# Four layers of attention: weight and bias products between the first two layers reordered, output-bias products moved into the attention loop

## The diff under test

It does four things. In layers 0 and 1 the output-bias products leave the place before the second V block and go behind the scores of tile 2, ahead of the turning of tile 0, into a bank of their own; they wait for the last value remainder. The final-bias products go to layer 2, behind its last u convolution. Between layers 0 and 1 the order becomes: u weights, group mean, V block 0, group variance, V block 1, the V blocks' bias columns, u bias; the wait of the u bias on the last layer's output goes. VectorE's additions that keep the two biases move along, with semaphores of their own.

```diff
-                else:
-                    make_o_bias(l)
                 for m in range(CT):
                     mm(banks[:, VW_BANK + t, 0:C], raw[:, l, 2, m, tile(t)], raw[:, l, 3, m, :], start=m == 0, stop=m == CT - 1)
+
+            def make_v_weights_bias(l, t):
+
                 for m in range(CT):
                     ins = mm(banks[:, VW_BANK + t, C:VW], raw[:, l, 0, m, tile(t)], col(l, "bk")[:, m:m + 1].to_broadcast([P, VW - C]), start=m == 0, stop=m == CT - 1)
                 ins.then_inc(vw_made[l], 1)
...
                 pe.wait_ge(bq_wide_set, l + 1)
-                if l:
-                    pe.wait_ge(x_new[l - 1], CT + 1)
...
             def make_o_bias(l):
 
-                dst = banks[:, VW_BANK + 1, VW:]
+                pe.wait_ge(v_lo_done[l], 4)
                 for t in range(CT):
                     for m in range(CT):
-                        mm(dst[:, t:t + 1], raw[:, l, 3, m, tile(t)], col(l, "bv")[:, m:m + 1], start=m == 0, stop=m == CT - 1)
-                if l == 1:
-                    pe.wait_ge(out_w_loaded, DMA)
-                    for t in range(CT):
-                        for g in range(NG):
-                            mm(dst[:, CT + t:CT + t + 1], out_w[:, g, tile(t)], col(3, "b")[:, 2 * NG + g:2 * NG + g + 1], start=g == 0, stop=g == NG - 1)
+                        ins = mm(banks[:, O_BIAS_BANK, t:t + 1], raw[:, l, 3, m, tile(t)], col(l, "bv")[:, m:m + 1], start=m == 0, stop=m == CT - 1)
+                ins.then_inc(o_bias_made[l], 1)
+
+            def make_out_bias():
+
+                pe.wait_ge(out_w_loaded, DMA)
+                pe.wait_ge(v_lo_done[2], 1)
+                for t in range(CT):
+                    for g in range(NG):
+                        ins = mm(banks[:, VW_BANK, t:t + 1], out_w[:, g, tile(t)], col(3, "b")[:, 2 * NG + g:2 * NG + g + 1], start=g == 0, stop=g == NG - 1)
+                ins.then_inc(out_b_made, 1)
...
                 if keys[0] == 0:
+                    if ch == 0 and mt == 1 and l < 2:
+                        pe.wait_ge(o_bias_done[l], 1)
...
                         if l == 0 and k < CT:
                             make_v_weights(0, k)
+                            make_v_weights_bias(0, k)
...
                     convolve_u(l, 3)
+                    make_out_bias()
                 scores(l, 0)
...
                     scores(l, it)
+                    if l < 2 and it == 2:
+                        make_o_bias(l)
                     if it >= LAG[l]:
                         turn(l, it - LAG[l])
...
             make_u_weights(1)
-            make_u_bias(1)
             group_mean(1)
             make_v_weights(1, 0)
             group_variance(1)
             make_v_weights(1, 1)
+            for t in range(CT):
+                make_v_weights_bias(1, t)
+            make_u_bias(1)
             attend(1)
...
                 for it in range(2, NT):
                     row_maximum(l, it)
+                    if l < 2 and it == 2:
+                        keep_o_bias(l)
```

More of the change, by code:

```diff
@@ L172, in build @@
         uw_hi_done, uw_lo_done, vw_hi_done, vw_lo_done = (sems(n, 2) for n in ("uw_hi_done", "uw_lo_done", "vw_hi_done", "vw_lo_done"))
-        u_bias_done = sems("u_bias_done", 2)
+        u_bias_done, o_bias_made, o_bias_done = (sems(n, 2) for n in ("u_bias_done", "o_bias_made", "o_bias_done"))
+        out_b_made, out_b_done = sem("out_b_made"), sem("out_b_done")
         gamma_done, ob2_done = sem("gamma_done"), sem("ob2_done")
@@ L225, in build @@
         BIAS_BANK, BIAS = 6, 8
+        O_BIAS_BANK = 7
         UNITS = [("q", 0, 0), ("k", 0, 0), ("v", 0, 0), ("v", 0, 1), ("k", 0, 1), ("q", 0, 1),
@@ L460, in convolve_values @@
                     pe.wait_ge(v_lo_done[l], j2 - 1)
+                if j2 == 2 and l == 2:
+                    pe.wait_ge(out_b_done, 1)
                 w, width = (v_w, VW) if l < 2 else (v_w2, C)
@@ L1045, in split_v_weights @@
                 dve.wait_ge(vw_hi_done[l], 1)
-                keep_o_bias(l)
                 tt(v_w[1][:, :, :], banks[:, VW_BANK:VW_BANK + CT, 0:VW], v_w[0][:, :, :].bitcast(F32), ALU.subtract).then_inc(vw_lo_done[l], 1)
@@ L1054, in keep_o_bias, with keep_out_bias @@
             def keep_o_bias(l):
[L1055 to L1058, removed]
+                dve.wait_ge(o_bias_made[l], 1)
+                tt(o_b[:, l, :], banks[:, O_BIAS_BANK, 0:CT], col(l, "bp"), ALU.add).then_inc(o_bias_done[l], 1)
+            def keep_out_bias():
+                dve.wait_ge(out_b_made, 1)
+                tt(out_b[:, :], banks[:, VW_BANK, 0:CT], col(3, "b_out"), ALU.add).then_inc(out_b_done, 1)
             def split_u(l, k):
@@ L1118, in attend @@
                     split_u(l, 3)
+                    keep_out_bias()
                 row_maximum(l, 0)
```

## What the kernel has to compute

```python
h = group_norm(x, w, b)
q, k, v = conv1x1(h, wq, bq), conv1x1(h, wk, bk), conv1x1(h, wv, bv)
attn = softmax(einsum('bic,bcj->bij', q2, k2) * C ** -0.5)
out = conv1x1(einsum('bcj,bij->bci', v2, attn), wp, bp)
x = x + out
```

## The kernel as it stood

| what | before |
|---|---|
| time, median of 3 (lowest to highest) | 370.17 us (369.88 to 370.48) |
| the profiled execution's own time | 372.63 us |
| its span, slowest core | 370.8 us |
| busy: PE / DVE / ACT / POOL | 91% / 59% / 45% / 42% |
| chain that ended last: PE / DVE / DMA / ACT | 71% / 19% / 4% / 3% |
| PE busy in 94.00:100.00, granted clock there | 6.00 us, 0.78 |

### Profiler output for the unedited kernel

The page is one execution under the profiler, slowest core; times in us unless marked ns, Lnnn a source line. Parts: engine busy times, 40 slices in busy tenths (PEclk is TensorE's granted clock), DMA queues, the critical chain, the costliest instruction groups (busy, mean ns, idle before and its releaser), DMA issues.

```text
span 370.8 us, 4603 instructions; the slowest of 8 cores (365.1 to 370.8 us)
## 1 busy us (share of the span) xinstructions
PE 337.0 (91%) x1776; PEld 231.3 (62%) x1776; DVE 219.3 (59%) x361; ACT 168.3 (45%) x301; POOL 156.4 (42%) x92
## 2 busy tenths in 40 slices
PE   0599999999999999998889998679999999999994
PEld 0379878788888787876568866544444545433331
DVE  0375679753746797635993376759867777701014
ACT  1043355420343464413883314354447657578820
POOL 0120356500003565000793341764645776698920
PEclk9969999999799999999989999999999999999999
DMA  7920000000000000000000024548200000000011
GB/s 100 301 117 2 1 0 2 1 2 0 0 2 0 2 1 1 2 0 0 2 0 0 2 73 98 142 112 204 58 1 2 0 1 2 0 3 1 2 57 57
DMA packets 6438, 12.48 MB, mean 34 GB/s; under 512 B 1584, under 2 KB 1776, under 8 KB 6416
## 3 DMA queue, kind: packets, MB, share of 16 engines
q1 hardware_dynamic: 5792, 11.11, 11.4%
q10 hardware_dynamic: 432, 0.67, 1.1%
q0 software_dynamic: 192, 0.39, 0.5%
HBM read 4.80 MB, written 1.05 MB: 16 GB/s over the span
## 4 chain that ended last, share of the span: by engine, by line
PE 71%; DVE 19%; DMA 4%; ACT 3%; issue 1%; ACTq 0%; POOL 0%
PE banks L364 30%; PE banks L643 9%; PE banks L654 8%; PE banks L615 5%; PE banks L491 4%; DVE row_max L1083 4%; PE banks L661 4%; DMA small<-in_small 4%; DVE half_max L1190 4%; DVE half_max L1178 4%; PE banks L440 3%; DVE full_max L1086 2%; DVE turned L1094 2%; PE banks L681 2%; ACT probs L781 2%; PE banks L390 1%
## 5 line engine op out<-in xcount | busy, mean ns | idle before, releaser
L1178 DVE TENSOR_REDUCE half_max<-banks 128x1 f32<-128x512 f32 x96 | 59.4, 681 | 19.8 <-PE banks L615 19.8
L364 PE MATMUL banks<-turned,v_hi 128*128 128x512 f32 x192 | 60.5, 396 | 0.0
L924 POOL TENSOR_TENSOR rden<-den,neg_one 128x1 f32<-128x1 f32 x24 | 13.0, 542 | 93.3 <-ACT probs L781 93.3
L643 PE MATMUL banks<-turned 97*128 97x512 f32 x128 | 48.3, 422 | 0.3 <-ACT h L882 0.3
L926 POOL TENSOR_TENSOR probs<-probs,rden 128x1024 f32<-128x1024 f32 x24 | 45.5, 1896 | 1.9
L615 PE MATMUL banks<-turned 96*128 96x512 f32 x96 | 39.7, 418 | 2.6 <-ACT probs3b L861 1.4
L643 PEld LDWEIGHTS banks<-turned 97*128 97x128 f32 x128 | 23.2, 188 | 27.9 <-issue 11.7
L781 ACT ACTIVATE probs<-banks,bias 128x1024 f32<-128x1024 f32 x24 | 26.8, 1117 | 29.0 <-DVE bias L1087 25.4
L364 PEld LDWEIGHTS banks<-turned,v_hi 128*128 128x128 f32 x192 | 35.1, 188 | 7.4 <-issue 0.7
L1094 DVE TENSOR_TENSOR turned<-banks,turned 128x512 fp32r<-128x512 f32 x48 | 30.9, 684 | 13.8 <-ACT turned L787 13.7
L364 PE MATMUL banks<-turned,v_lo 128*128 128x512 f32 x96 | 37.5, 391 | 0.0
(11 more groups left out here) (164 smaller groups left out, 628.5 us busy)
## 6 DMA issues: line engine op xcount, KB each, us to landing
raw<-in_w SPq DMA_DIRECT2D x4, 512.0 KB, 14.8
turned<-u_lo SPq DMA_DIRECT2D x24, 64.0 KB, 2.0
turned<-v_lo SPq DMA_DIRECT2D x12, 128.0 KB, 2.3
turned<-v_hi SPq DMA_DIRECT2D x12, 128.0 KB, 2.3
turned<-u_hi SPq DMA_DIRECT2D x18, 64.0 KB, 2.0
out<-xa SPq DMA_DIRECT2D x4, 256.0 KB, 2.5
raw<-in_w SPq DMA_DIRECT2D x1, 768.0 KB, 15.0
xa<-in_x ACTq DMA_DIRECT2D x1, 512.0 KB, 10.3
```

Source lines behind the costliest of these rows:

```text
L364: ins = mm(dst, lhs[i], rhs[j], start=first and n == 0, stop=last and n == 2)
L643: mm(dst, stacks[g][1][0:ST + 1, jt // TCH, hd, tile(jt % TCH)], stacks[g][0][0:ST + 1, ch, hd, :], start=True, stop=True).then_inc(ring3_ ...
L1178: nc.vector.tensor_reduce(half_max[:, n % 2, m // NCH, m % NCH:m % NCH + 1], max_bank(c), AX_X, ALU.max).then_inc(max3_done, 1)
```

## Timing with the edit

Change in run time: -0.7%.

The changed kernel takes 368.22 us (median of 20 runs, 366.88 to 370.99) where the kernel before takes 370.53 us beside it (median of 20). The ratio is 0.993 with a 95% interval of 0.9909 to 0.9952: 0.5% to 0.9% faster, or 1.8 to 3.4 us. The ratio uses undisturbed executions only.

A forecast was written before the change was run, and what follows sets the result against it. TensorE's order was taken to bound the kernel where the change acts. Removed products (-2.7 us) and output-bias products coming back (+0.9 us) sum to -1.8 us, giving 368.4 us, range 367.0 to 369.9 us.

The forecast's parts named there:

- Removed products: Eight bias products leave TensorE's order between layers 0 and 1, 1.8 us; four leave layer 0, 0.9 us; 2.7 us removed.
- The first input: First convolution's input after the layer 0 to 1 boundary: about 1.1 us earlier, so it should not become the limit.
- The boundary term: Between layers 0 and 1: eight tiny bias products leaving TensorE's order save 1.8 us.
- Products coming back: Ahead of the first turned tile, layers 0 and 1: 1.1 us delay, 0.69 us wait absorbs part, 0.45 us left each.
- Final-bias products free in layer 2: In layer 2 the final-bias products fit in a TensorE wait of 1.55 us.
- The clock, not counted: First convolution after the boundary runs at TensorE's lower clock; avoiding that would gain about 1 us more, not counted on.
- The strongest way to a slower kernel: Lower clock in both layers' next scores, about 1.2 us each; boundary gain only 1.2 us; about 371.3 us in all.

## Review

### Why the prediction was right, and where a term was off

The forecast was 368.4 us, 1.8 us faster. Measured were 368.22 us and a ratio of 0.993 (0.9909 to 0.9952), 1.8 to 3.4 us. The boundary below is the stretch from the u weights of layer 1 to its first scores. On most cores TensorE's clock falls there from 1.00 to 0.50 for a while; where it stayed low about twice as long, that counts as two low-clock stretches.

The main cause is shown. TensorE's order limits the boundary between the first two layers, and the change takes 1.78 us of tiny bias products, of one column each, out of it while it lets the group mean go first. With one low-clock stretch in each, the boundary shrinks by 1.36 us, from 17.86 to 16.50 us. Neither half does this in the rows. With the new order alone it grew to 18.28 us, and the kernel was slower (ratio 1.0061, 1.002 to 1.0102). With only the bias products moved it was 17.42 us, because TensorE then stood still for 1.24 us until ScalarE had written the first normalised input. Alone the halves give +0.42 and -0.44 us, together -1.36 us.

The times of whole runs confirm the removal and leave the share of the order open. Averaged over the eight cores and over the runs that the ratios use, a core's span was 367.4 us before, 368.8 us with the new order alone, 365.2 us with only the products moved and 364.9 us with the whole change, all on one chip; from the scatter of the runs, each is known to within about 0.3 us. So the products moved alone bring 2.2 us of 2.5 us, and the order brings 0.3 us more, give or take 0.4 us. The rows of the one profile with the old order kept sum to about -1.6 us on the mean of its cores, clock included (-0.92 in layer 0, -1.26 at the boundary, +0.27 in each attention loop); the rest of the 2.2 us is not explained.

Step by step:

- **Removed products, 1.8 us at the boundary and 0.9 us in layer 0: right.** The kernel with the new order alone and the whole change differ at the boundary by 18.28 - 16.50 = 1.78 us; in layer 0 the stretch from the second u convolution to the first scores shrank by 9.29 - 8.37 = 0.92 us.
- **The first input comes 1.1 us earlier and does not take over: right.** ScalarE began it 5.11 us behind the u weights instead of 6.46 us, 1.35 us earlier. That this was needed shows in the kernel that kept the old order, where the input did take over.
- **The boundary term was mis-sized: 1.8 us forecast, 1.36 us measured.** The prediction counted the mean's move as free. Before, the u-bias products filled the time in which VectorE ends the statistics. With the mean first, TensorE starts its next work 2.05 us behind the u weights instead of 1.73 us. In all, the new order by itself cost 0.42 us at the boundary, of which this wait is 0.32 us.
- **Products coming back, 0.45 us in each of layers 0 and 1: mis-sized the other way, 0.26 us measured.** The first turned tile fell back by 1.22 us, a little more than the 1.1 us forecast. Up to the second, 0.80 us came back and not 0.7 us, as the wait of 0.69 us had gone. Behind it, turning that tile took 1.03 us where it took 1.16 us behind the wait. With the products issued twice each layer grew by 0.90 us, the whole of the second group, so this wait was all there was to fill.
- **Final-bias products free in layer 2: right.** The wait ahead of its first scores fell from 1.55 to 0.77 us and the same engine ends it.
- **The clock, not counted: it did matter.** The prediction named about 1 us for a low pace avoided and left it out of the sum. The low pace did not go away. In two profiles of the changed kernel 13 of 16 cores still had one low stretch in the convolutions of the boundary, at 1.6 us each; three had none, and none had two. Before, in one profile, two of eight had two. The mean of the boundary over the cores went from 18.26 to 16.20 us, 2.06 us, so about 0.7 us beside the 1.36 us is the clock in these profiles.
- **The strongest way to a slower kernel, tiny products ahead of the first turned tiles that bring the lower clock into the scores of both layers at 1.2 us each, did not come with one group of products.** From the first scores to the second turned tile, both layers took 15.9 us on all cores in both profiles. It did come in layer 1 with the products issued twice: on five of eight cores the clock fell and cost 1.6 us, so the price of 1.2 us was too low. In layer 0 it fell on none even then.

The terms along the path sum to -0.92 - 1.36 + 0.26 + 0.26 = -1.76 us, against a forecast of -1.8 us. That the sum came out so close is luck: two errors of sizing, +0.42 and -0.38 us, nearly cancelled. The medians differ by 2.3 us and the centre of the ratio gives 2.6 us. The rest fits the fewer low-clock stretches, but between intervals as wide as these it is argued and not shown. A rival is the start, which the change does not touch: TensorE's first product waits until the weights have landed, which was 6.92 to 10.88 us into the span before and 7.21 to 10.62 us after, by core, and the metric is the slowest core. The averages over cores and runs above, which differ by 2.5 us, are less exposed to it. Nor do device times show what the order is worth once the products are moved: 0.995 (0.9926 to 0.9974) without it, 0.995 (0.9923 to 0.9977) with it on the same chip. The 0.92 us (1.23 us where the clock does not fall) comes from one trace of each kernel alone.

### What to carry to other kernels

Where one engine's order and a chain of small steps on other engines end almost together, shortening one only uncovers the other: test both halves alone before crediting either. A product put first also loses what it used to hide behind, so price the wait that a reorder exposes. And tiny products in a row can have a price beyond their own time: here a second group of four ahead of a turned tile left TensorE's clock low for the large products behind on five of eight cores in one of two layers, while four that were put into a wait of 1.55 us cost nothing.

### What the hardware showed that was not expected

- TensorE's clock fell without a pause in its work. In 94.23:96.23 of core 4 of the changed kernel TensorE is busy for 2.00 of 2.00 us and the clock falls to a mean of 0.89, then to 0.50. What came before was 20 records of one or two columns. Later in layer 1, with the output-bias products issued twice, the clock fell on five of eight cores right behind 16 records of one column, at the turned tile; with the eight records of the changed kernel it fell there on none of eight cores, in each of two profiles. That the tiny products bring the fall is argued from these counts. The Trainium skill, page "TensorE: Matmul & The Clock Gate", section "HAM oscillation — how this bites in real kernels", warns of idle gaps on this engine. Here there was none between the wait of 0.16 us for the statistics and the fall, and the measurement decides: the clock fell without such a gap.
- The same group costs differently with the clock. Eight tiny records take 1.03 us at full clock and 1.37 us where it falls among them, while a 512-column product goes from 0.39 to 0.63 us.
- A tiny product costs about as much as its weight load. Eight records of one column start 0.89 to 0.91 us ahead of the next group, 0.11 us each. Behind wide products eight records of one column (L402 of the kernel before, 91.83 to 92.64) and eight of two columns (L395 of the changed kernel, 92.55 to 93.36) both take 0.81 us. The Trainium skill, the same page, section "LDWEIGHTS (loading the stationary operand)", gives the time of a weight load as columns / 1.2 ns, an estimate of 107 ns for 128 columns. The trace agrees: 0.89 us for eight is 111 ns each.
